# Turning layer inputs by DMA transpose instead of TensorE in a four-batch attention and expert block

### What is the reference?

```python
x = x + _layernorm(attn(_layernorm(x)))
x = x + _layernorm(ffn(_layernorm(x)))

# attn: qk = x @ Wqk.T + b ; softmax(q k^T) / sqrt(128) ; @ v ; @ Wo.T + b
# ffn:
router_input = concat([h, modality_ratio])          # ratio of mean |h| over text and vision rows
gate_scores = softmax(router_input @ gate_w + gate_b)
top_val, top_idx = top_k(gate_scores, 2)
pre = einsum('bsd,edf->ebsf', h, w1) + b1
act = stack([tanh(pre[0]), gelu(pre[1]), silu(pre[2])])
expert_out = einsum('ebsf,efd->ebsd', act, w2) + b2
moe_out = sum over i < 2 of top_val[..., i] * expert_out[top_idx[:, 0, i], b]
```

### What was edited?

For batches 1 to 3 the tail's normalised tile is written as two f16 halves in rows (`hrow`), and for batches 2 and 3 the front's too (`xrow`); SyncE then issues a DMA transpose for each half, straight into `ht` or `xt`. ScalarE writes the high half, VectorE normalises the f32 tile in place and subtracts. Batch 1's front is still turned by TensorE, and so is all of batch 0. The slots of fronts, scores and tails are shifted, and during such a front the loads of expert units move: the last unit of the first layer from slot 13 to 16, and the four of the second layer from slots 16 (two), 25 and 37 to 33 (two), 37 and 39.

```diff
+def turned_by_dma(slots):
+    return dict(stats=table(slots), high=moved(slots, 3), norm=moved(slots, 3), low=moved(slots, 4), turn=moved(slots, 5))
...
-BESIDE = beside_plan(front=(2, 5, 8, 11, 18, 21, 24, 27), lags=(2, 4, 4, 5), qk=(17, 18, 33, 34),
-                     v={19: (0, 1), 20: (2, 3), 35: (4, 5), 36: (6, 7)}, maxima=40, scores=64,
-                     heads=(103, 110, 117, 124, 147, 151, 155, 159), hlags=(2, 3, 5, 6),
-                     hidden=(143, 147, 151, 155, 159, 163, 167, 171), glags=(2, 3, 6), sums=178, onward=182)
+FIRST_BESIDE = beside_plan(front=turned_by_matmul((2, 5, 8, 11, 18, 21, 24, 27)), qk=(17, 18, 33, 34),
+                           v={19: (0, 1), 20: (2, 3), 35: (4, 5), 36: (6, 7)}, maxima=40, scores=64,
+                           heads=(106, 112, 118, 124, 148, 152, 156, 160), hlags=(2, 3, 5, 6),
+                           hidden=(142, 146, 150, 154, 158, 162, 166, 170), glags=(2, 3, 4, 8), sums=179, onward=183)
+BESIDE = beside_plan(front=turned_by_dma((0, 3, 6, 9, 17, 20, 23, 26)), qk=(20, 21, 36, 37),
+                     v={22: (0, 1), 23: (2, 3), 38: (4, 5), 39: (6, 7)}, maxima=43, scores=67,
+                     heads=(109, 115, 121, 127, 148, 152, 156, 160), hlags=(2, 3, 5, 6),
+                     hidden=(142, 146, 150, 154, 158, 162, 166, 170), glags=(2, 3, 4, 8), sums=179, onward=183)
...
+        def turn_x(b, t):
+            sp.wait_ge(front_lo, b * TT + t + 1)
...
+            for a in range(2):
+                sp.dma_start_transpose(xt[a][:, :, t % 4 * P:(t % 4 + 1) * P], x_row(t, a)).then_inc(x_turned[t], 16)
+
+        def turn_h(b, t):
+            sp.wait_ge(tail_lo, b * TT + t + 1)
+            if t == 0:
+                sp.wait_ge(l1_mm, 2 * b * HALF_JOB)
+            for a in range(2):
+                sp.dma_start_transpose(ht[a][:, :, t * P:(t + 1) * P], hrow[:, t % 2, a, :]).then_inc(h_turned[t], 16)
...
+                rows = eb and eb + 1 < NB and rank == 0
+                if sk == (16 if rows else 13):
                     load_unit(expert_of(job), job, 0, 3)
-                if sk == (46 if job == 0 else 16):
+                if sk == (46 if job == 0 else 33 if rows else 16):
                     e = expert_of(job)
                     load_unit(e, job, 1, 2)
                     load_unit(e, job, 1, 3)
-                if sk == (29 if job == 0 else 25):
+                if sk == (29 if job == 0 else 37 if rows else 25):
                     load_unit(expert_of(job), job, 1, 0)
-                if sk == (39 if job == 0 else 37):
+                if sk == (39 if job == 0 or rows else 37):
                     load_unit(expert_of(job), job, 1, 1)
...
         def gate_tile(b, t):
-            pe.wait_ge(tail_lo, b * TT + t + 1)
+            if b:
+                pe.wait_ge(h_turned[t], b * 32)
+            else:
+                pe.wait_ge(tail_lo, t + 1)
...
-            if k in s.turn:
+            if b < 2 and k in s.turn:
                 front_tile(b, s.turn[k])
...
-            if k in s.hturn:
-                tail_tile(b, s.hturn[k])
+            if b == 0 and k in s.hturn:
+                tail_tile(s.hturn[k])
...
+        def row_high(b, t):
+            if t == 0:
+                act.wait_ge(gate_done, b)
+            if t >= 2:
+                act.wait_ge(x_turned[t - 2], (b - 1) * 32)
+            normalise("x", b, t, x_row(t, 0), xa[:, t % 3, :]).then_inc(front_hi, 1)
...
+        def hrow_normal(b, t):
             dve.wait_ge(tail_hi, b * TT + t + 1)
-            low(ht, t, turn_bank(b, t)).then_inc(tail_lo, 1)
+            dve.wait_ge(x1_stored[t % 4], b * 32 + (t // 4 + 1) * 16)
+            nc.vector.tensor_scalar(xres[:, t % 4, :], xres[:, t % 4, :], mv["x1"][:, t, 0:1], rstd["x1"][:, t:t + 1],
+                                    ALU.subtract, ALU.mult).then_inc(tail_norm, 1)
+
+        def hrow_low(b, t):
+            dve.wait_ge(tail_norm, b * TT + t + 1)
+            if t >= 2:
+                dve.wait_ge(h_turned[t - 2], b * 32)
+            nc.vector.tensor_tensor(hrow[:, t % 2, 1, :], xres[:, t % 4, :], hrow[:, t % 2, 0, :], ALU.subtract
+                                    ).then_inc(tail_lo, 1)
```

More of the change, by code:

```diff
@@ L138, in bare_plan, with beside_plan @@
         gate=table((171, 177, 192, 212, 218, 225, 233, 237)), sums=239, order=242, onward=241)
-def beside_plan(front, lags, qk, v, maxima, scores, heads, hlags, hidden, glags, sums, onward):
+def beside_plan(front, qk, v, maxima, scores, heads, hlags, hidden, glags, sums, onward):
     joins = [maxima + 16 * u + 16 for u in range(UNITS)]
@@ L146, in beside_plan @@
     return Plan(
-        stats=table(front), norm=moved(front, lags[0]), turn=moved(front, lags[1]), high=moved(front, lags[2]),
-        low=moved(front, lags[3]), qk={k: ((n, 0, NPROD),) for n, k in enumerate(qk)}, qk_evac=moved(qk, 1),
+        **front, qk={k: ((n, 0, NPROD),) for n, k in enumerate(qk)}, qk_evac=moved(qk, 1),
         v={k: tuple((u, 0, NPROD) for u in us) for k, us in v.items()}, v_evac=v,
@@ L154, in beside_plan, with turned_by_matmul @@
         y_fin=moved(heads, hlags[1]), y_norm=moved(heads, hlags[2]), resid=moved(heads, hlags[2]),
-        x1=moved(heads, hlags[3]), x1_fin=moved(heads, hlags[3]), hnorm=table(hidden), hturn=moved(hidden, glags[0]),
-        hhigh=moved(hidden, glags[1]), hlow=moved(hidden, glags[1]), habs=moved(hidden, glags[1]),
-        gate=moved(hidden, glags[2]), sums=sums, order=sums + 4, onward=onward)
+        x1=moved(heads, hlags[3]), x1_fin=moved(heads, hlags[3]), hhigh=table(hidden), hnorm=moved(hidden, glags[0]),
+        hlow=moved(hidden, glags[1]), habs=moved(hidden, glags[1]), hturn=moved(hidden, glags[2]),
+        gate=moved(hidden, glags[3]), sums=sums, order=sums + 4, onward=onward)
 BARE = bare_plan()
-BESIDE = beside_plan(front=(2, 5, 8, 11, 18, 21, 24, 27), lags=(2, 4, 4, 5), qk=(17, 18, 33, 34),
-                     v={19: (0, 1), 20: (2, 3), 35: (4, 5), 36: (6, 7)}, maxima=40, scores=64,
-                     heads=(103, 110, 117, 124, 147, 151, 155, 159), hlags=(2, 3, 5, 6),
-                     hidden=(143, 147, 151, 155, 159, 163, 167, 171), glags=(2, 3, 6), sums=178, onward=182)
+def turned_by_matmul(slots):
+    return dict(stats=table(slots), norm=moved(slots, 2), turn=moved(slots, 4), high=moved(slots, 4), low=moved(slots, 5))
+def turned_by_dma(slots):
[8 more added lines that the diff above has]
+                     hidden=(142, 146, 150, 154, 158, 162, 166, 170), glags=(2, 3, 4, 8), sums=179, onward=183)
 PLACE = ((4, 0, 1, 4), (0, 1, 2, 3))
@@ L252, in program @@
     bo = at("bo", [P, D], F32, r1 + 36 * kb)
+    xrow = [at("xrow0_hi", [P, D], F16, r1 + 40 * kb), at("xrow0_lo", [P, D], F16, r1 + 46 * kb)]
+    xrow_odd = at("xrow1", [P, 2, D], F16, 149 * kb - 512)
+    hrow = at("hrow", [P, 2, 2, D], F16, r1 + 24 * kb)
+    habs = at("habs", [P, D], F16, r1 + 40 * kb)
     place = [201 * kb - 512]
@@ L328, in program @@
     front_lo = sem("front_lo")
+    x_turned = [sem(f"x_turned{t}") for t in range(TT)]
     wqkv_in = sem("wqkv_in")
@@ L365, in program @@
     tail_lo = sem("tail_lo")
+    h_turned = [sem(f"h_turned{t}") for t in range(TT)]
     abs_done = sem("abs_done")
@@ L403, in attention_slot @@
         b, k = divmod(K - FIRST, SLOTS)
-        return (b + 1, k, BESIDE) if b + 1 < NB else (None, 0, None)
+        return (b + 1, k, BESIDE if b else FIRST_BESIDE) if b + 1 < NB else (None, 0, None)
     def expert_slot(K, lag):
@@ L446, in score_bank @@
         return PAIR[1] if b or i % 2 == 0 else PAIR[0]
-    def turn_bank(b, t):
-        return PAIR[1] if b else EXPERT[0]
     def probs_at(b, i):
@@ L455, in x_tile, with x_row @@
         return xa[:, t % 3, :] if b else xa0[:, t, :]
+    def x_row(t, a):
+        return xrow_odd[:, a, :] if t % 2 else xrow[a][:]
     def x_half(b, half):
@@ L482, in load_x @@
             if t >= 3:
-                sp.wait_ge(front_tp, b * TT + t - 2)
+                sp.wait_ge(front_lo, b * TT + t - 2)
             else:
-                sp.wait_ge(tail_norm, b * TT)
+                sp.wait_ge(tail_norm if b == 1 else tail_lo, b * TT)
+                sp.wait_ge(abs_done, b * TT)
                 sp.wait_ge(x1_stored[t], b * 32)
             sp.dma_start(xa[:, t % 3, :], x_v[b, t]).then_inc(xa_landed[t % 3], 16)
+        def turn_x(b, t):
+            sp.wait_ge(front_lo, b * TT + t + 1)
+            if t == 0:
+                sp.wait_ge(gate_done, b)
+                sp.wait_ge(x1_stored[3], b * 32)
+            if t == 4:
+                sp.wait_ge(v_mm, b * TT + 4)
+            for a in range(2):
[6 more added lines that the diff above has]
+                sp.dma_start_transpose(ht[a][:, :, t * P:(t + 1) * P], hrow[:, t % 2, a, :]).then_inc(h_turned[t], 16)
         def load_wqkv(b):
@@ L545, in load_residual @@
             else:
-                sp.wait_ge(tail_norm, b * TT + t - 3)
+                sp.wait_ge(tail_lo if b else tail_norm, b * TT + t - 3)
+                if b:
```

(112 more changed lines are left out.)

### What does the profiler show before the change?

The page is one execution under the profiler, slowest core; times in us unless marked ns, Lnnn a source line. Parts: engine busy times, 40 slices in busy tenths (PEclk is TensorE's granted clock), DMA queues, the critical chain, the costliest instruction groups (busy, mean ns, idle before and its releaser), DMA issues.

```text
span 2021.3 us, 27209 instructions
## 1 busy us (share of the span) xinstructions
PE 1936.3 (96%) x11006; PEld 843.9 (42%) x11006; DVE 945.5 (47%) x1446; ACT 731.5 (36%) x892; POOL 494.1 (24%) x582
## 2 busy tenths in 40 slices
PE   6688799999999999999999999999999999999998
PEld 4212455333335545433334545533333554444443
DVE  6785554755334553465532654375533452121122
ACT  4168422144554432224453522214454432311211
POOL 7678578000122420000021530000012241000013
PEclk8799899999999999999999999999999999999999
DMA  6776577322123562211132464212212244212323
GB/s 236 245 251 229 198 258 262 128 84 84 74 84 121 185 210 96 89 63 64 64 115 95 152 236 143 96 42 84 84 74 112 98 167 157 84 53 86 133 85 123
DMA packets 95273, 264.90 MB, mean 131 GB/s; under 512 B 11296, under 2 KB 49440, under 8 KB 86560
## 3 DMA queue, kind: packets, MB, share of 16 engines
q1 hardware_dynamic: 95136, 263.06, 36.9%
HBM read 181.10 MB, written 81.92 MB: 130 GB/s over the span
## 4 chain that ended last, share of the span: by engine, by line
PE 81%; DVE 6%; POOL 5%; DMA 2%; issue 2%; ACT 2%; SPq 1%; POOLq 0%; DVEq 0%; ACTq 0%
PE ps L1051 32%; PE ps L1062 29%; PE ps L930 6%; PE ps L832 3%; PE ps L916 3%; PE ps L880 3%; POOL xres L738 2%; PE ps L848 1%; PE ps L972 1%; PE ps L811 1%; DVE mpart L1361 1%; POOL wso L755 1%; PE ps L987 1%; DVE mpart L1357 1%; DVE ht L1317 1%
## 5 line engine op out<-in xcount | busy, mean ns | idle before, releaser
L1051 PE MATMUL ps<-ht,wring 128*128 128x512 f16 x3072 | 694.9, 380 | 4.6 <-DMA wring<-scr_w 4.6
L1062 PE MATMUL ps<-wring,hid 128*128 128x512 f16 x3072 | 695.4, 379 | 0.0
L1051 PEld LDWEIGHTS ps<-ht,wring 128*128 128x128 f16 x3072 | 293.4, 98 | 380.0 <-issue 53.5
L1062 PEld LDWEIGHTS ps<-wring,hid 128*128 128x128 f16 x3072 | 286.8, 98 | 387.6 <-issue 68.3
L1164 ACT ACTIVATE p<-ps 128x1024 f32<-128x1024 f32 x256 | 259.1, 1024 | 328.4 <-PE ps L916 327.6
L1357 DVE TENSOR_REDUCE mpart<-ps 128x2 f32<-128x1024 f32 x218 | 266.0, 1225 | 194.8 <-PE ps L880 193.9
L1496 DVE TENSOR_TENSOR hid<-act,hid 128x512 f16<-128x512 f32 x128 | 99.1, 774 | 342.5 <-ACT hid L1216 342.2
L1215 ACT ACTIVATE act<-ps,b 128x512 f32<-128x512 f32 x128 | 87.7, 685 | 347.1 <-PE ps L1051 347.1
L725 POOL TENSOR_TENSOR vare_y<-mv_y,eps 128x1 f32<-128x1 f32 x32 | 6.1, 190 | 706.4 <-DVE mv_y L1311 706.4
L1515 DVE SCALAR_TENSOR_TENSOR zt<-ps,tvs,zt 128x512 f32<-128x512 f32 x128 | 95.4, 745 | 171.2 <-PE ps L1062 171.2
L930 PE MATMUL ps<-p,v 128*32 128x512 f32 x1024 | 137.2, 608 | 0.5 <-ACT p L1164 0.4
(11 more groups left out here) (141 smaller groups left out, 1615.9 us busy)
## 6 DMA issues: line engine op xcount, KB each, us to landing
wring<-scr_w SPq DMA_DIRECT2D x63, 1024.0 KB, 5.9
scr_w<-wso SPq DMA_DIRECT2D x36, 512.0 KB, 7.3
xa<-in_x SPq DMA_DIRECT2D x32, 512.0 KB, 4.8
xres<-in_x SPq DMA_DIRECT2D x32, 512.0 KB, 4.2
scr_x<-xres SPq DMA_DIRECT2D x32, 512.0 KB, 2.7
scr_z<-zt SPq DMA_DIRECT2D x32, 512.0 KB, 2.7
zt<-scr_z SPq DMA_DIRECT2D x32, 512.0 KB, 4.2
x1b<-scr_x SPq DMA_DIRECT2D x32, 512.0 KB, 4.1
```

What stands on the lines that cost most here:

```text
L1051: last = pe.matmul(dst, wring[:, slot, c, w, f % 2 * P:(f % 2 + 1) * P], ht[a][:, c, half * BANK:(half + 1) * BANK], start=third == 0 and ...
L1062: last = pe.matmul(dst, hid[a][:, c, t * P:(t + 1) * P], wring[:, 2 * dh:2 * dh + 2, c, w, :], start=c == 0 and i == 0, stop=c == DC - 1 a ...
```

### How fast was the old version?

| what | value |
|---|---|
| time, median of 3 runs | 2025.2 us (2024.0 to 2026.02) |
| profiled execution | 2022.97 us, span 2021.3 us |
| TensorE busy | 1936.3 us (96%) |
| VectorE, ScalarE, GpSimd busy | 945.5, 731.5, 494.1 us |
| share of TensorE in the chain that ended last | 81% |
| DMA queue q1 | 263.06 MB, 36.9% of 16 engines |
| transposes of fronts (L811) and of tails (L987) | 36.2 us busy each, 256 instructions each |
| TensorE's longest waits | 8.9 us for L811 on ScalarE, 7.9 us in 14 waits for L880 on VectorE |

### Faster or slower?

About level: a run takes 0.48% less time than it did.

| | before | after |
|---|---|---|
| time, median of 6 runs | 2025.8 us (2024.0 to 2027.62) | 2015.88 us (2012.32 to 2019.12) |
| ratio after to before | | 0.9952, 95% interval 0.9942 to 0.9963 |
| profiled execution, and its span | 2022.97 us, 2021.3 us | 2012.32 us, 2010.6 us |
| TensorE busy | 1936.3 us | 1914.2 us |
| mean granted clock of TensorE | 0.987 | 0.983 |

The change gained about 10 us, where 32 were forecast.

The account below looks back on a forecast made before the run. The prediction took TensorE to bound the kernel where the change acts: 2025.2 - 34.8 = 1990.4 us, and with about 3 us allowed for waiting on late transposes or units, 1993 us. The range was 1984 to 2020 us.

Parts of the forecast that it names:

- TensorE bounds the stretch: Where the change acts: TensorE, busy 98.59 of 100 us, sets the time, so work taken from it comes straight off.
- a turned tile costs it 0.87 us: Three tails and two fronts: 40 turned tiles leave TensorE at 0.87 us each, 34.8 us in all.
- I allow about 3 us for TensorE waiting on a late transpose or unit: Queue shared by transposes and expert units: lateness there adds about 3 us of TensorE waiting.
- The expert units, which the forecast feared for: Expert weight loads of 5.9 us, moved later and sharing one in-order queue with the transposes, might come late.
- it should just fit: Tails: a tile's two halves land in 3 to 6 us; the gate follows four slots, about 6.7 us, after issue.
- is little more than half busy: Tails: VectorE has room for about 0.8 us more normalisation per tile.
- The strongest way to the other side: Tails: transposes take say 13 us a tile, each tail ends some 20 us late, about 2060 us; slower overall 0.15.

### Why was the prediction right in direction and wrong in size?

**Right: TensorE bounds the stretch, and a turned tile costs it 0.87 us.** The forecast took 40 tiles x 0.87 = 34.8 us from TensorE. From the first to the last matmul of the first expert layer the kernel with the change took 12.4 us less. With three waits eased (the q/k copies moved behind the front's transposes, the gate two slots later, the tail's projections spaced by five slots) that stretch took 31.0 us less, in one profile of each. So nearly all of the 34.8 us was there to be had.

**Wrong, and the main cause: "I allow about 3 us for TensorE waiting on a late transpose or unit".** It waited 10.2 us in six places for transposes of the tails and 6.7 us in two places for ScalarE, which stood behind a late transpose of the fronts: 16.9 us. After five of these eight waits it ran some 3.4 us at 1.2 GHz, which cost 1.4 to 1.7 us each (30 matmuls took 8.32 instead of 6.63 us), some 8 us. The term of 3 us thus measured about 25 us, and the clock had no term in the sum at all. Other waits became shorter, so that in the stretch TensorE's idle time grew by 11.8 us (from 11.6 to 23.4); its time at 1.2 GHz grew by 20.4 us (from 3.4 to 23.8), which costs up to half of that. 34.8 - 11.8 - 10.2 is 12.8 us, and 12.4 were measured. One of the slow pieces followed a wait of 2.39 us in batch 1's front, which TensorE still turns; the wait was 1.05 us before, and why it grew stays open. The expert units, which the forecast feared for, were not late.

**Wrong: "it should just fit", on four slots for a tail's transposes.** The forecast reckoned 3 to 6 us for both halves in four slots of about 6.7 us. From the first issue to the second landing they took 4.4 to 6.5 us (median 5.3), and two gate tiles four slots apart lay some 7.9 us apart without a wait, so there was more room than reckoned. What failed is the start. Ahead of the first gate that waited in each tail, SyncE, waiting for an output store, issued them 3.2 to 3.9 us after VectorE had the rows ready. In batch 2 the rows of the next tile were ready only at 1150.5 us, for a gate tile that was due at 1153.0 us. Taking SyncE's wait away alone moved TensorE's wait to the next tile (2014.46 us); two more slots ahead of the gate removed it (2010.16 us).

**Too coarse: VectorE "is little more than half busy".** That was the mean of 100 us. In the 20 us around the first late tile, VectorE was busy for 15.35 and GpSimd for 13.82 us. A tile of the tail passes from VectorE's statistics to GpSimd's reciprocal root, ScalarE's normalisation, GpSimd's addition of the residual, and VectorE again. In batch 1's tail the starts of that addition lay 10.6 us apart before and 11.35 us after, on average of three, while TensorE's own pace of 10.0 us from projection to projection, where it did not wait, became 0.87 us shorter. This suggests, but does not show, that the tail was nearly paced by this loop before the change and that the late transposes hid it: with the gate two slots later TensorE waited 9.6 us in six places for VectorE instead. With that and the q/k copies moved, the kernel took 2001.11 us. Taking the added 0.8 us of normalisation from VectorE to ScalarE on top did not help (2001.23 us). Spacing the tiles wider on top shortened the waits, but by total time (1998.54 us) the two were not told apart, and the additions then lay 11.1 to 13.8 us apart, so the loop has no fixed length. How much of the rest is this loop stays open.

**Not foreseen: the front.** The forecast looked at landing times and the weights' queue. It did not look at what lies ahead of a transpose in SyncE's order. Six copies and a wait for a store stood between two tiles' transposes, 9 us in all, and a row buffer freed that late held ScalarE, whose queue also evacuates the expert groups. Moving those copies behind the last tile, with nothing else changed, took the time from 2015.88 to 2007.22 us (ratios to the kernel before 0.9952 and 0.9900, with intervals that do not meet); the two waits and the clock behind them come to 10.1 us.

The strongest way to the other side, a transpose of 13 us a tile, did not occur. The Trainium skill says (Advanced Engine Details and Errata, DMA Advanced Topics, on X-Bar Transpose) that on TRN2 transposing DMAs are as fast as regular ones. On landing this trace comes near that: the two halves of a tile, 512 KB, need 5.3 us from the first issue to the second landing, where a plain load of a 512 KB tile takes 4.4 to 4.7 us. On issue it does not: one transpose takes SyncE 1.3 us, a plain load of a tile 0.4 to 0.5 us.

### What carries over to other kernels?

Work taken from the bounding engine is a gain only as far as its replacement arrives in time at every point: list for each new transfer what stands ahead of it in its issuing queue, its issue time times the number of issues, its landing, and the slots it has. Look for the loop across the other engines that comes next once the bounding engine is faster, by the spacing of one of its operations from tile to tile, not by a mean busy share. A wait of 2 us on TensorE is dearer than 2 us where the clock falls behind it, here by 1.4 to 1.7 us.

### What did the hardware show?

- VectorE's subtraction from PSUM took 1.17 to 1.23 us before the change, beside GpSimd too. The same subtraction with both inputs in SBUF took 1.23 us alone and up to 3.13 us beside GpSimd's additions of 128x1024, and GpSimd's addition went from 2.36 to 3.32 us. The Trainium skill (GPSIMD Engine Reference, Specifications) says that GpSimd's SBUF interfaces are shared with VectorE, with contention for instructions that have two SBUF inputs; this trace agrees.
- In the kernel with the change, waits of TensorE of 1.86 to 2.06 us on transposes, of 2.39 us in batch 1's front and of 3.3 us on ScalarE were each followed by 3.4 us at 1.2 GHz; waits of 1.2 to 1.7 us in the same stretch were not. The length of a wait alone does not decide it: with the q/k copies and the gate both moved, TensorE waited 2.20 us for VectorE once in each tail, and only two of the three waits were followed by such a piece.
- 80 DMA transposes raised the packets from 95,273 to 179,752 for 21 MB more, and the DMA share of the tail stretch from 0.46 to 0.76. No other transfer's median landing rose by more than 0.7 us.
